# A transformer-like layer with a state-space mixer and a routed feed-forward: reordering VectorE's work in the layer's round

### Which function is being tuned?

```python
# mixer: projection, causal convolution of 4 taps, recurrence
zxbcdt = einsum('btd,pd->btp', layernorm(h), W_in)
dt   = softplus(zxbcdt[..., -16:] + dt_bias)
conv = conv_b + sum(xp[:, k:k + T, :] * conv_w[:, k] for k in range(4))
xBC  = silu(conv)                       # x: 1024 channels, B and C: 64 each
hst  = hst * exp(dt_t * A) + dt_t * B_t * x_t      # scan over t
y    = (hst @ C_t + D * x) * silu(z)
h    = h + rmsnorm(y) @ W_out.T
# router: softmax over 32 experts, best 8, weights, 4 of them rerouted
p = softmax(layernorm(h) @ gate.T)
top, idx = top_k(p, 8)
w = top / max(sum(top), 1e-12)
cand = sim[idx[4:8], idx[0:4]]          # best primary for each secondary
new  = where(max(cand) < 0.5, idx[4:8], idx[argmax(cand)])
# experts: y += (silu(g) * u) @ wd.T * combine weight
```

### What was edited?

Five edits, all in the order of VectorE's instructions. The first step of the pair's step sizes (`step_sums`) is issued ahead of the fourth of eight `skip` operations instead of behind it. The taps of two convolution tiles alternate (tiles 3 and 4, 5 and 6, 7 and 8 of ten), and the score matrix (`gram`) follows tile 8 instead of tile 7. The softmax is scaled by one operation instead of three. In the router's choice the three maxima come first and then the three index searches, and the routing weights are normalized behind the one-hots. The taps of the last tile stand between the products and the sums of `router_weights`.

```diff
-                def conv(i, c):
+                def conv_tap(i, c, back, front=None):
 ...
-                    dve.wait_ge(id_done, i * N_CONV + c + 1)
-                    for back in range(1, TAPS):
 ...
-                        if back < TAPS - 1:
-                            own.step(ins)
+                    if back == 1:
+                        dve.wait_ge(id_done, i * N_CONV + c + 1)
+                    else:
+                        own.wait(front)
+                    out = xa[0:rows, m, :, back:SEQ]
+                    ins = v.scalar_tensor_tensor(out, src[:, :, 0:SEQ - back], cw[0:rows, m, TAPS - 1 - back:TAPS - back], out,
+                                                 ALU.mult, ALU.add)
+                    if back < TAPS - 1:
+                        return own.mark(ins)
+                    ins.then_inc(conv_done, 1)
+                def conv_two(i, c):
+                    first = conv_tap(i, c, 1), conv_tap(i, c + 1, 1)
+                    second = conv_tap(i, c, 2, first[0]), conv_tap(i, c + 1, 2, first[1])
+                    conv_tap(i, c, 3, second[0])
+                    conv_tap(i, c + 1, 3, second[1])
 ...
                     own.step(v.reciprocal(sm[:], sm[:]))
+                    own.step(v.tensor_tensor(lg[:], lg[:], sm[:].unsqueeze(2).to_broadcast([P, 3, E]), ALU.mult))
+                    found = [own.mark(v.max(top[:, j], lg[:, j])) for j in range(3)]
                     for j in range(3):
-                        own.step(v.tensor_scalar(lg[:, j], lg[:, j], sm[:, j:j + 1], None, ALU.mult))
-                    for j in range(3):
-                        own.step(v.max(top[:, j], lg[:, j]))
-                        own.mark(v.max_index(topi[:, j], top[:, j], lg[:, j]))
-                    own.step(v.tensor_reduce(sm[:], top[:], AX.X, ALU.add))
-                    own.step(v.tensor_copy(topf[:], topi[:]))
-                    own.step(v.tensor_scalar(sm[:], sm[:], 1e-12, None, ALU.max))
-                    own.step(v.reciprocal(sm[:], sm[:]))
-                    own.step(v.tensor_tensor(wts[:], top[:], sm[:].unsqueeze(2).to_broadcast([P, 3, TOPK]), ALU.mult))
+                        own.wait(found[j])
+                        picked = own.mark(v.max_index(topi[:, j], top[:, j], lg[:, j]))
+                    total = own.mark(v.tensor_reduce(sm[:], top[:], AX.X, ALU.add))
+                    own.wait(picked)
+                    chosen = own.mark(v.tensor_copy(topf[:], topi[:]))
+                    own.wait(total)
+                    guarded = own.mark(v.tensor_scalar(sm[:], sm[:], 1e-12, None, ALU.max))
+                    own.wait(chosen)
                     iot = iota_e[:].unsqueeze(1).to_broadcast([P, 3 * TOPK, E])
                     v.tensor_tensor(ohk, iot, ...).then_inc(oh_done, 1)
-                    dve.wait_ge(oh_done, k + 1)
+                    own.wait(guarded)
+                    own.step(v.reciprocal(sm[:], sm[:]))
+                    own.mark(v.tensor_tensor(wts[:], top[:], sm[:].unsqueeze(2).to_broadcast([P, 3, TOPK]), ALU.mult))
-                def router_weights(k):
+                def router_weights(k, i, c):
+                    dve.wait_ge(oh_done, k + 1)
+                    own.wait()
                     dve.wait_ge(sim_pe, k + 1)
 ...
+                    tap = None
                     for j in range(3):
-                        own.step(v.tensor_tensor(pr, ..., ALU.mult))
+                        times = own.mark(v.tensor_tensor(pr, ..., ALU.mult))
+                        if c is not None:
+                            tap = conv_tap(i, c, j + 1, tap)
+                        own.wait(times)
                         own.step(v.tensor_reduce(sims[:, j], pr, AX.X, ALU.add))
 ...
                     if pairs(i):
-                        for q in range(4):
-                            skip(i, q)
+                        skip(i, 0)
+                        skip(i, 1)
+                        skip(i, 2)
                     if pairs(n):
                         step_sums(n)
-                    elif listed_late(w):
+                    if pairs(i):
+                        skip(i, 3)
+                    if not pairs(n) and listed_late(w):
                         router_places(w)
 ...
                     if pairs(n):
-                        for c in range(2, N_CONV):
-                            conv(n, c)
-                            if c == 7:
-                                gram(n)
+                        conv(n, 2)
+                        conv_two(n, 3)
+                        conv_two(n, 5)
+                        conv_two(n, 7)
+                        gram(n)
+                        if not pairs(r):
+                            conv(n, 9)
                     if pairs(r):
-                        router_weights(r)
+                        router_weights(r, n, 9 if pairs(n) else None)
```

More of the change, by code:

```diff
@@ L1440, in conv @@
                     src = bank(kind, i, k)[0:rows, 0:2 * SEQ].rearrange("p (b t) -> p b t", b=2)
-                    dve.wait_ge(id_done, i * N_CONV + c + 1)
-                    for back in range(1, TAPS):
-                        out = xa[0:rows, m, :, back:SEQ]
-                        ins = v.scalar_tensor_tensor(out, src[:, :, 0:SEQ - back], cw[0:rows, m, TAPS - 1 - back:TAPS - back], out,
-                                                     ALU.mult, ALU.add)
-                        if back < TAPS - 1:
-                            own.step(ins)
-                        else:
-                            ins.then_inc(conv_done, 1)
+                    if back == 1:
[8 more added lines that the diff above has]
+                    ins.then_inc(conv_done, 1)
+                def conv(i, c):
+                    first = conv_tap(i, c, 1)
+                    second = conv_tap(i, c, 2, first)
+                    conv_tap(i, c, 3, second)
+                def conv_two(i, c):
[3 more added lines that the diff above has]
+                    conv_tap(i, c + 1, 3, second[1])
                 def skip(i, q):
@@ L1535, in router_weights @@
                     pr = prod[:, 0:SEC * PRIM * E].rearrange("p (a b e) -> p a b e", a=SEC, b=PRIM)
+                    tap = None
                     for j in range(3):
-                        own.step(v.tensor_tensor(pr, sim_rows[:, j].unsqueeze(2).to_broadcast([P, SEC, PRIM, E]),
-                                                 oh[:, j, 0:PRIM].unsqueeze(1).to_broadcast([P, SEC, PRIM, E]), ALU.mult))
+                        times = own.mark(v.tensor_tensor(pr, sim_rows[:, j].unsqueeze(2).to_broadcast([P, SEC, PRIM, E]),
+                                                         oh[:, j, 0:PRIM].unsqueeze(1).to_broadcast([P, SEC, PRIM, E]), ALU.mult))
+                        if c is not None:
+                            tap = conv_tap(i, c, j + 1, tap)
+                        own.wait(times)
                         own.step(v.tensor_reduce(sims[:, j], pr, AX.X, ALU.add))
```

### What did one profiled run look like?

The page is one execution under the profiler, slowest core; times in us unless marked ns, Lnnn a source line. Parts: engine busy times, 40 slices in busy tenths (PEclk is TensorE's granted clock), DMA queues, the critical chain, the costliest instruction groups (busy, mean ns, idle before and its releaser), DMA issues. The chain is left out here.

```text
span 1721.9 us, 31397 instructions
## 1 busy us (share of the span) xinstructions
PE 1555.4 (90%) x9263; PEld 1128.6 (66%) x9264; DVE 973.9 (57%) x2309; ACT 728.7 (42%) x1592; POOL 789.2 (46%) x678
## 2 busy tenths in 40 slices
PE   7999999997699999999999870399999999999997
PEld 6999999983665775766757440266666666566564
DVE  5555554531667999999999655143443434343343
ACT  2524343430857857758668110133333333333332
POOL 4330300001032338778776767455455545455554
PEclk9999999997789999999999575699999999999999
DMA  7220000003433553534433110477677777767765
GB/s 275 80 62 1 13 1 14 1 13 117 145 105 96 157 149 95 160 104 121 127 91 105 39 39 2 158 159 183 165 168 168 166 175 171 184 160 195 158 111 99
DMA packets 97702, 195.19 MB, mean 113 GB/s; under 512 B 38391, under 2 KB 46879, under 8 KB 92880
## 3 DMA queue, kind: packets, MB, share of 16 engines
q0 software_dynamic: 36992, 88.26, 23.7%
q1 hardware_dynamic: 60624, 105.78, 20.0%
HBM read 144.15 MB, written 49.84 MB: 113 GB/s over the span
## 5 line engine op out<-in xcount | busy, mean ns | idle before, releaser
L1917 PE MATMUL moe_ps_gu<-moe_wgu,moe_xt 128*128 x960 | 332.6, 490 | 0.0
L1775 POOL DMA_INDIRECT out_h<-moe_yy,moe_idx_s x121 | 190.8, 1577 | 253.8 <-DVE moe_idx_s L1837 112.5
L1029 POOL DMA_INDIRECT scratch_slots<-lay_toki,lay_slot x192 | 218.0, 1136 | 57.3 <-issue 57.2
L1917 PEld LDWEIGHTS moe_ps_gu<-moe_wgu,moe_xt 128*128 128x128 f32 x960 | 173.8, 191 | 97.2 <-issue 1.5
L1814 ACT ACTIVATE moe_sl<-moe_ps_gu 128x192 f32<-128x192 f32 x120 | 39.6, 330 | 366.0 <-PE moe_ps_gu L1917 366.0
L1305 PE MATMUL lay_ring<-head_wout,lay_yb 128*128 128x512 f32 x384 | 171.8, 601 | 3.3 <-POOL lay_yb L1001 3.3
L1444 DVE SCALAR_TENSOR_TENSOR lay_xa<-lay_ring,head_cw,lay_xa 128x378 f32<-128x378 f32 (+5 forms) x240 | 141.6, 609 | 50.3 <-ACT lay_xa L1092 44.4
L1221 PE MATMUL lay_ring<-lay_xnt,win_sb 128*128 128x128 f32 (+2 forms) x1152 | 161.2, 285 | 1.5 <-ACT lay_zs L1161 0.7
L1769 POOL DMA_INDIRECT moe_xg<-scratch_xg,moe_idx_g x123 | 131.0, 1065 | 48.2 <-issue 23.6
L1221 PEld LDWEIGHTS lay_ring<-lay_xnt,win_sb 128*128 128x128 f32 (+2 forms) x1152 | 144.3, 192 | 6.9 <-ACT lay_zs L1161 1.8
L247 POOL TENSOR_TENSOR tok_vv<-tok_w 128x512 f32<-128x512 f32 x16 | 16.6, 1038 | 262.6 <-ACT tok_w L449 227.1
(11 more groups left out here) (291 smaller groups left out, 2943.9 us busy)
## 6 DMA issues: line engine op xcount, KB each, us to landing
lay_m<-scratch_cum SPq DMA_DIRECT2D x16, 1536.0 KB, 9.0
moe_wgu<-in_wgu SPq DMA_DIRECT2D x32, 768.0 KB, 5.3
moe_wd<-in_wd SPq DMA_DIRECT2D x32, 384.0 KB, 7.2
out_h<-lay_hres SPq DMA_DIRECT2D x48, 128.0 KB
scratch_xg<-lay_x SPq DMA_DIRECT2D x48, 128.0 KB
win_sb<-in_win SPq DMA_DIRECT2D x1, 4384.0 KB, 16.4
tok_u_raw<-in_tok_u SPq DMA_DIRECT2D x16, 256.0 KB, 4.3
tok_v_raw<-in_tok_v SPq DMA_DIRECT2D x16, 256.0 KB, 4.7
```

What stands on the lines that cost most here:

```text
L1029: pool.indirect_dma_start(out=a["slots"], out_offset=bass.IndirectOffsetOnAxis(ap=slot[i % 2][:, j, k:k + 1], axis=0), in_=toki[i % 2][:, ...
L1775: pool.indirect_dma_start(out=a["out"], out_offset=bass.IndirectOffsetOnAxis(ap=idx_s[n][:, 0:1], axis=0), in_=yy[n][:], in_offset=None, b ...
L1917: last = mm(ps_gu[b][:], xt[b][:, t], wgu[:, bass.ds(r * KD + t, 1)].rearrange("p o n -> p (o n)"), start=t == 0, stop=t == KD - 1)
```

### How long did it take before?

| | before |
|---|---|
| time, median of 3 runs | 1730.07 us (1727.66 to 1734.97) |
| span of the profiled execution (first to last instruction) | 1721.9 us |
| TensorE busy, share of the span | 1555.4 us, 90% |
| VectorE busy | 973.9 us, 57% |
| GpSimd busy | 789.2 us, 46% |
| ScalarE busy | 728.7 us, 42% |
| layer, 485 to 1040 us: TensorE / VectorE / ScalarE busy | 514.92 / 471.99 / 336.00 us |
| experts, 1040 to 1722 us: TensorE / VectorE busy | 600.40 / 265.09 us |
| mean granted TensorE clock | 0.938 |

### What happened to the run time?

Run time went down by 0.84%.

The changed kernel took 1711.82 us (median of 4 runs, 1708.78 to 1718.24), the kernel before beside it 1729.24 us (4 runs, 1727.66 to 1734.97): a ratio of 0.9916 with a 95% interval from 0.9892 to 0.9939.

What follows compares the result with a forecast made beforehand. It took nearly full VectorE to bound the layer's rounds. Six full rounds give 6 us (about 1.0 each), the first two 1 to 1.5, the last two about 2: about 9 us in sum, so 1721 us, range 1711 to 1731.

Steps and rivals of the forecast that it cites:

- The taps: Convolution to residuals: twelve dependencies filled save 1.4 us, last tile 0.6, 0.85 given back; about 1.0 us a round.
- The step product: Step sums around the fourth skip: the new place only exchanges two operations and should be neutral.
- the prediction's way to a slower time: Fourth skip 6 us later, banks freed late: TensorE stalls about 1 us more a round, near 1739 us; chance 0.07.
- The router's choice: Softmax and reordered choice save some 1.2 us a round, but nothing in full rounds, hidden by the first-tap wait.
- "about 2 us" of the last two rounds: Last two rounds, where the router's chain lies open: about 2 us gained.

Runs made afterwards that it cites:

- a larger comparison: The whole change run again on another chip against the kernel before: 1720.23 us against 1727.38 (9 and 14 runs), ratio 0.9953 (0.9927 to 0.9978).

### Why was the prediction right, and in which steps it was wrong?

The prediction was 1721 us, 9 us less than before, in a range from 1711 to 1731. The measured 1711.82 us lies at its lower edge; a larger comparison put the same kernel 7 us below the kernel before. The main cause of the measured gain is shorter rounds of the layer: the distance between two pairs' first residuals fell from 68.68 to 67.00 us in a full round, 10.2 us over seven of them. An estimated 1.3 us of these come from the clock and not the code: the trace before has one more round in which TensorE's granted clock fell, and such a round was 1.3 us longer. Two parts of the change make the rest. The taps gave 1.1 us a round when they were changed alone (67.58 us), the step product 0.65 us when it was moved alone (68.03 us), or 0.17 us in a round in which it had been shorter (3.67 us instead of 4.11).

**The taps: right in mechanism and size.** The prediction took 1.4 us from twelve filled dependencies, gave back 0.85 us for a new wait at the fifth x tile, whose first tap ScalarE makes late, and added 0.6 us for the tile between the router's products: about 1.0 us a round. The stretch from the first tap to the scaling of the square sums went from 25.99 to 24.99 us, with a new wait of 0.93 us at that tile. A filled dependency was worth 0.11 to 0.12 us.

**The step product: wrong.** "The step product's new place only exchanges two operations and should be neutral" was the step that failed. The operation took 4.11 us before, beside a neighbour of the same shape with 0.55 us, and ended with GpSimd's gate product. It takes 0.60 us when it is issued ahead of the skip that lets GpSimd start. It also takes 0.60 us in its old place if GpSimd alone is held back by one skip, and that shows the cause. The trace of before had the row, but it was read as the operation's own cost; the prediction's way to a slower time, a fourth skip 6 us later, rests on the same reading. The step sums in fact took 2.5 us ahead of that skip (686.84 to 689.31), and TensorE stalled less, not more (its waits for the residuals fell from 8.9 to 3.5 us). The Trainium skill has the rule, in "SBUF — State Buffer", section "Who interferes with whom": a VectorE instruction with two SBUF inputs contends with a GpSimd instruction that reads SBUF. The trace agrees: the step product reads two tensors from SBUF and ended 0.4 us behind GpSimd's product, while skips with one input in PSUM ran beside the same kind of product at 0.33 us each.

**Only a part of the freed time is on the path.** Of the 3.5 us that VectorE gained in a round through the move, the round became 0.65 us shorter. TensorE got banks earlier (0.68 us less from the list places to the x projections, 9.61 us instead of 10.29), because ScalarE, which empties them, waits for GpSimd's gate product; TensorE's small waits for ScalarE there, 0.7 us in three waits before, are gone with the move alone and stay with the taps alone. Beyond that its own projections set ScalarE's first tap, and VectorE's wait for that tap grew from 0.29 to 1.59 us, with another 1.09 us of waiting for TensorE at the last skip.

**The router's choice: right in the rounds, wrong at the end.** In full rounds nothing was expected of it, because VectorE already waited behind it. Changed alone, it lengthened that wait from 0.29 to 1.37 us and did not shorten the round. The one operation that now scales the softmax reads two tensors from SBUF, and where it met GpSimd's gate product it took longer too: 1.49 us instead of 0.35 in one round, ending 0.11 us behind that product, and 1.88 us in the last distance, ending 0.13 us behind. That looks like the wait of the step product, but no run tests it (VectorE, then GpSimd, after the change):

```profile
562.33 1.49 DVE L1527 TENSOR_TENSOR lay_lg<-lay_lg,lay_sm 128x96 f32<-128x96 f32 x1
```

```profile
560.26 3.45 POOL L1001 TENSOR_TENSOR lay_yb<-lay_yb,lay_zs 128x1536 f32<-128x1536 f32 x1 [0.33 <-DVE lay_yb L1469]
```

The "about 2 us" of the last two rounds did not come. From the last pair's first residual (1010.73 before, 1000.90 after) to GpSimd's first instruction of the experts (1093.84 and 1083.90) it is 83.11 us before and 83.00 after. GpSimd is in the way there, with the scatters of the last two lists, one every 1.28 us. Its timeline before, at the last list:

```profile
1058.34 0.97 POOL L1029 DMA_INDIRECT scratch_slots<-lay_toki,lay_slot  x1 [0.30 <-issue]
1059.33 0.25 POOL L1014 TENSOR_TENSOR lay_slotf<-lay_posk,lay_hif 128x24 f32<-128x24 f32 x1
```

It goes from the last scatter of one list straight to the next list, so the router's results were there and an earlier router finds GpSimd busy. VectorE did begin the places of that last list 1.6 us earlier, 39.47 us behind the residual instead of 41.07, but GpSimd began the list at 48.48 us instead of 48.60.

So it was in part luck that the sum came out near, as two errors offset one another: nothing for the step product, which gave some 2 us (an estimate: 1.9 us in the four distances with the clock at 1.00 before and with the move alone), and 2 us at the end that did not come.

**What stays open.** The first comparison says 17 us in the medians, the second 7, and the trace of the layer 10, some 9 without the clock. The experts, whose code did not change, took 617 to 626 us in eight profiles, and single runs of the kernel before spread from 1717 to 1735 us; the 17 us are not explained beyond that scatter.

### What carries over to other kernels?

An operation that is several times as long as a neighbour of the same shape may be waiting inside its own row: lay the timeline of the other engines beside it before calling it a cost or moving it. Time that a busy engine gains shortens a round only as far as the next engine's schedule lets it; follow the gain to the next wait on that engine, here ScalarE's first tap behind TensorE's projections. Alternating two independent chains removes the gap of each dependency, 0.11 to 0.12 us here, but the second chain's input must be there early, or a part is given back in a new wait.

### What did the runs show of the hardware?

The wait of the step product does not appear as idle time: the profile counts it as busy, 26.6 us in seven operations before (mean 3796 ns) and 4.2 us after (mean 605 ns). The busy share of an engine can hold waiting for another one. It made no difference which of the two started first: the step product waited when it started 0.46 us behind GpSimd's product and when it started 0.23 us ahead of it.

TensorE's granted clock fell in some rounds and not in others with the same code. In both profiles of the whole change it fell some 5 to 9 us behind a pair's first residual, where TensorE had waited; with the taps alone and with the change without the choice it fell some 25 us behind one. Such a round was 1.3 us longer (68.2 against 66.9 us with the whole change): the first projection behind the wait took 1.69 us instead of 1.07. These rounds, and not the code, are a part of why two profiles of one kernel differ.
